# A one-layer vision tower on eight cores: weight loads on a second queue, PSUM banks reassigned, and a new order of work

**Profile.** How to read it: one execution, slowest core, us unless ns; L and a number is a source line. 1 busy time by engine, 2 the same in 40 slices (tenths; PEclk the granted TensorE clock), 3 DMA queues, 4 the chain that set the end, 5 groups by cost and what they waited for, 6 DMA issues and landing times.

```text
span 105.7 us, 2485 instructions; the slowest of 8 cores (101.8 to 105.7 us)
## 1 busy us (share of the span) xinstructions
PE 94.4 (89%) x949; PEld 87.6 (83%) x949; DVE 70.3 (66%) x221; ACT 48.4 (46%) x118; POOL 44.1 (42%) x54
## 2 busy tenths in 40 slices
PE   5997979399988999999999999989899999999840
PEld 5996969299987999996998899979799978786620
DVE  0047485668079938459575478999999884872880
ACT  0727452456286053965736422111539646594100
POOL 4000002060877919594629924899483430000000
PEclk9999999966999999999999999999999999999996
DMA  2999999899920000000000000000000000000284
GB/s 66 188 200 249 260 323 214 227 235 264 347 84 0 3 0 6 3 0 0 0 6 0 0 0 0 0 9 0 0 0 3 6 0 0 0 6 0 58 246 151
DMA packets 4955, 8.34 MB, mean 79 GB/s; under 512 B 480, under 2 KB 4064, under 8 KB 4944
## 3 DMA queue, kind: packets, MB, share of 16 engines
q1 hardware_dynamic: 4944, 8.20, 28.5%
HBM read 6.99 MB, written 1.20 MB: 77 GB/s over the span
## 4 chain that ended last, share of the span: by engine, by line
PE 39%; DMA 20%; DVE 17%; POOL 7%; ACT 5%; issue 4%; SPq 2%; DVEq 0%; ACTq 0%; POOLq 0%
PE bank L1026 35%; DMA x_raw<-in_x 20%; PE bank L1192 3%; POOL x_lo L381 3%; POOL rstd L389 2%; DVE h L863 2%; DVE st L707 2%; DVE spec_lo L730 2%; DVE h L766 2%; POOL slot_norm L429 2%; DVE x_lo L686 1%; ACT L581 1%; SPq L346 1%; SPq L353 1%; ACT x_hi L475 1%
## 5 line engine op out<-in xcount | busy, mean ns | idle before, releaser
L1026 PE MATMUL bank<-w_tok_hi,x_hi 128*98 128x192 f32 x96 | 24.3, 268 | 4.2 <-DVE x_lo L686 2.2
L1026 PE MATMUL bank<-w_tok_lo,x_hi 128*98 128x192 f32 x96 | 23.5, 260 | 0.0
L1026 PE MATMUL bank<-w_tok_hi,x_lo 128*98 128x192 f32 x96 | 23.5, 260 | 0.0
L1026 PEld LDWEIGHTS bank<-w_tok_hi,x_hi 128*98 128x98 f32 x96 | 16.0, 172 | 5.1 <-DVE x_lo L686 2.6
L1026 PEld LDWEIGHTS bank<-w_tok_lo,x_hi 128*98 128x98 f32 x96 | 15.9, 173 | 0.0
L1026 PEld LDWEIGHTS bank<-w_tok_hi,x_lo 128*98 128x98 f32 x96 | 15.9, 173 | 0.0
L1026 PE MATMUL bank<-w_tok_hi 128*98 128x192 f32 x97 | 15.6, 277 | 0.0
L389 POOL TENSOR_TENSOR rstd<-var,neg_halves 98x2 f32<-98x2 f32 (+1 forms) x7 | 5.2, 746 | 18.5 <-issue 15.9
L1026 PE MATMUL bank<-w_p,mix 96*98 96x192 f32 (+1 forms) x64 | 11.9, 328 | 0.5 <-DVE h L766 0.5
L1026 PEld LDWEIGHTS bank<-w_tok_hi 128*98 128x98 f32 x97 | 11.2, 164 | 0.9 <-issue 0.9
L413 POOL TENSOR_TENSOR u_spec<-v_own,v_cross 98x384 f32<-98x384 f32 x8 | 8.7, 1089 | 6.5 <-DVE v_own L752 3.7
(11 more groups left out here) (113 smaller groups left out, 210.2 us busy)
## 6 DMA issues: line engine op xcount, KB each, us to landing
x_raw<-in_x SPq DMA_DIRECT2D x5, 588.0 KB, 13.3
x_raw<-in_x SPq DMA_DIRECT2D x9, 196.0 KB, 6.6
out<-h SPq DMA_DIRECT2D x8, 147.0 KB
w_tok<-in_w_tok SPq DMA_DIRECT2D x3, 192.0 KB, 5.4
pack<-in_pack SPq DMA_DIRECT2D x1, 514.0 KB, 13.9
pack<-in_pack SPq DMA_DIRECT2D x1, 428.8 KB, 15.5
w_p<-in_w_p SPq DMA_DIRECT2D x1, 192.0 KB, 13.4
pack<-in_pack SPq DMA_DIRECT2D x1, 162.0 KB, 10.8
```

What stands on the lines that cost most here:

```text
L1026: return nc.tensor.matmul(dst, lhsT, rhs, start=start, stop=stop)
```

**Old kernel.**

| what | before |
|---|---|
| device time, median of 3 | 107.54 us (107.4 to 108.06) |
| profiled execution: its time | 107.56 us |
| profiled execution: span of the slowest core (core 3) | 105.7 us |
| spans of the 8 cores | 101.8 to 105.7 us |
| busy share of the span: TensorE, VectorE, ScalarE, GpSimd | 89%, 66%, 46%, 42% |
| read from HBM, written | 6.99 MB, 1.20 MB |
| chain that ended last: TensorE, DMA, VectorE, GpSimd, ScalarE | 39%, 20%, 17%, 7%, 5% |

**Computes.**

```python
h = patches(x) @ tok_W + tok_b                       # 196 tokens of 768 values -> 192
a = layernorm(h)
z = softmax(a @ W_A, over tokens)                    # 12 heads
V = (a @ W_V) split in heads
h = h + (circular correlation of z and V over tokens, / N) @ W_proj + b_proj
X = layernorm(h)
Xn = X / (|X| + eps);  sp = slots / (|slots| + eps) * scale
logits = Xn @ sp                                     # 8 experts x 4 slots
D = softmax(logits, over tokens);  C = softmax(logits, over slots)
Xt = D^T @ Xn                                        # 32 slot inputs
H = gelu(Xt @ W_down + b_down);  Yt = H @ W_up + b_up
out = h + C @ Yt
```

**Change tried.** The embedding's three weight loads are issued by ScalarE at the start of its program; SyncE issues the patches without them. The bias of the embedding comes from HBM already repeated over 128 rows. The inverse transform writes bank 7 instead of bank 0; the softmax and coefficient work that had banks 6 and 7 shares bank 6; the second feed-forward group uses banks 6 and 0; the last two images' embeddings both use bank 0. The fixed order of work on all four compute engines is different: on TensorE the first forward transform comes before the embedding of image 4, the second group's down projection before the first group's up projection, and the 97 `keep_warm` products are placed otherwise; at the start there are 5+1+2+2 warm-up products instead of 8+2+1+1, and three waits are gone between them.

```diff
-        I, J = bank[0], bank[1]
+        J, I = bank[1], bank[7]
-        S = bank[6:8]
-        F = (A, S)
+        S = bank[6]
+        F = (A, (S, E[0]))
+        def embed_bank(n):
+            return E[n % 2] if n < IMAGES - 2 else E[0]
...
 SyncE:
-            for j, ks in enumerate(CHUNKS):
-                sp.dma_start(w_tok[:, ks, :], w_tok_in[:, ks, :]).then_inc(s_wtok[j], 16)
+            for j in range(NCH):
                 load_chunk(0, j)
...
-            sp.dma_start(b_tok[:, :],
-                         tok_b.rearrange("(o e) -> o e", o=1).to_broadcast([128, DIM])).then_inc(s_btok, 16)
+            sp.dma_start(b_tok[:, :], tok_b).then_inc(s_btok, 16)
...
 GpSimd:
             rstd(0)
             sums(0)
+            value_weights_low()
+            patches_low(5)
             rstd(1)
-            patches_low(5)
             rstd(2)
-            value_weights_low()
...
 ScalarE:
+            for j, ks in enumerate(CHUNKS):
+                act.dma_start(w_tok[:, ks, :], w_tok_in[:, ks, :]).then_inc(s_wtok[j], 16)
             act.wait_ge(s_fill, 1)
             tok_weights_high(0)
...
 VectorE (start of the embedding and the first layernorm):
+            patches_low(6)
             moments(2)
+            moments(3)
+            embedded(4)
             shift(1)
-            embedded(3)
-            embedded(4)
+            square_slots()
             shift(2)
-            stats1(3)
-            moments(3)
+            embedded(5)
             stats1(4)
-            patches_low(6)
...
 TensorE:
-                after(pe, s_h, n - 1)
+                after(pe, s_h, n - 1 if n < IMAGES - 1 else n)
...
-                if n == 0:
-                    pe.wait_ge(s_h, IMAGES)
                 pe.wait_ge(s_u, n + 1)
...
-            warm_up(8)
+            warm_up(5)
             pe.wait_ge(s_wtok[0], 16)
-            warm_up(2)
-            pe.wait_ge(s_xc[0][0], 16)
-            warm_up(1)
-            pe.wait_ge(s_whi, 1)
             warm_up(1)
             first_chunk(0)
+            warm_up(2)
             first_chunk(1)
+            warm_up(2)
             first_chunk(2)
...
             embed(3)
+            forward(0)
             embed(4)
             embed(5)
-            forward(0)
             embed(6)
...
             inverse(6)
-            keep_warm(1, before_combine=True)
+            keep_warm(9, before_combine=True)
             project(5)
...
             expert_down(0)
-            keep_warm(3, before_combine=True)
+            turn_slots(1)
             turn_combine(0)
-            keep_warm(3, before_combine=True)
-            turn_slots(1)
+            keep_warm(4, before_combine=True)
+            expert_down(1)
+            expert_up(0)
             turn_combine(1)
             keep_warm(4, before_combine=True)
-            expert_up(0)
-            expert_down(1)
             combine(0)
```

More of the change, by code:

```diff
@@ L448, in _ @@
             rstd(5)
+            slot_roots()
             sums(4)
-            slot_roots()
             sums(5)
@@ L460, in _ @@
             crossed(5)
+            crossed(6)
             roots(0)
-            crossed(6)
             crossed(7)
@@ L508, in heads_exp @@
                 after(act, s_zn, k)
-                nc.scalar.activation(z_e[:, :], S[0][0:QH, 0:TOK], ACT.Exp, bias=z_m[:, 0:1],
+                nc.scalar.activation(z_e[:, :], S[0:QH, 0:TOK], ACT.Exp, bias=z_m[:, 0:1],
                                      accum_out=z_m[:, 1:2]).then_inc(s_zexp, 1)
@@ L513, in soft_out @@
                 act.wait_ge(s_zturn, k + 1)
-                nc.scalar.copy(z_t[:, :, :], halves_of(S[1], HALF, QH)).then_inc(s_zt, 1)
+                nc.scalar.copy(z_t[:, :, :], S[0:HALF, TOK:TOK + 2 * QH].rearrange("p (c k) -> p c k", c=2)).then_inc(s_zt, 1)
             def coefs(k):
                 act.wait_ge(s_cf, k + 1)
-                c = S[0][0:HALF, 0:3 * QH].rearrange("p (k b h) -> p k b h", k=3, b=QI)
+                c = S[0:HALF, 0:3 * QH].rearrange("p (k b h) -> p k b h", k=3, b=QI)
                 nc.scalar.copy(coef[k][:, 0:3, :, :], c)
@@ L603, in _ @@
             chunk_high(2, 2)
-            load_table(ACT.Exp, 0)
             patches_high(3)
             normed(0)
+            load_table(ACT.Exp, 0)
+            value_weights_high()
             patches_high(4)
-            value_weights_high()
             patches_high(5)
+            spectra_high(0)
             patches_high(6)
@@ L613, in _ @@
             normed(2)
-            spectra_high(0)
+            normed(3)
             spectra_high(1)
-            normed(3)
             spectra_high(2)
@@ L619, in _ @@
             values_out(0)
+            values_out(1)
             normed(4)
@@ L622, in _ @@
             normed(6)
-            values_out(1)
             values_out(2)
@@ L631, in _ @@
             spectra_high(6)
+            values_out(4)
             coefs(0)
-            values_out(4)
+            values_out(5)
             spectra_high(7)
-            values_out(5)
             values_out(6)
@@ L647, in _ @@
             mixed_sine(6)
+            mixed_sine(7)
             unit(0)
             unit(1)
-            mixed_sine(7)
             unit(2)
+            unit(3)
             turned_units(0)
-            unit(3)
             turned_units(1)
-            unit(4)
             turned_units(2)
             turned_units(3)
+            unit(4)
             logits_out(0)
@@ L671, in _ @@
             load_table(ACT.Gelu, 1)
+            slots_out(1)
             gelu(0)
             combine_out(0)
-            slots_out(1)
+            gelu(1)
+            y_out(0)
             combine_out(1)
-            y_out(0)
-            gelu(1)
             y_out(1)
@@ L699, in embedded @@
                     dve.wait_ge(s_btok, 16)
-                nc.vector.tensor_tensor(h[:, n, :, :], halves_of(E[n % 2], HALF, DIM),
+                nc.vector.tensor_tensor(h[:, n, :, :], halves_of(embed_bank(n), HALF, DIM),
                                         b_tok[0:HALF, :].unsqueeze(1).to_broadcast([HALF, 2, DIM]),
@@ L734, in head_max @@
                 dve.wait_ge(s_zp, k + 1)
-                nc.vector.tensor_reduce(z_m[:, 0:1], S[0][0:QH, 0:TOK], AX.X, ALU.max, negate=True).then_inc(s_zmax, 1)
+                nc.vector.tensor_reduce(z_m[:, 0:1], S[0:QH, 0:TOK], AX.X, ALU.max, negate=True).then_inc(s_zmax, 1)
             def head_norm(k):
@@ L904, in _ @@
             chunk_low(1, 2)
+            stats1(0)
             chunk_low(2, 0)
-            stats1(0)
             chunk_low(2, 1)
             chunk_low(2, 2)
+            moments(0)
             embedded(1)
-            moments(0)
+            shift(0)
             patches_low(3)
-            shift(0)
+            embedded(2)
             stats1(1)
-            embedded(2)
+            patches_low(4)
+            stats1(2)
+            embedded(3)
+            stats1(3)
+            spectra_low(0)
             moments(1)
-            stats1(2)
-            patches_low(4)
+            patches_low(6)
             moments(2)
+            moments(3)
+            embedded(4)
             shift(1)
-            embedded(3)
-            embedded(4)
+            square_slots()
             shift(2)
-            stats1(3)
-            moments(3)
+            embedded(5)
             stats1(4)
-            patches_low(6)
-            embedded(5)
             shift(3)
             stats1(5)
-            patches_low(7)
[L931 to L937, removed]
+            embedded(6)
+            stats1(6)
+            moments(4)
+            spectra_low(1)
+            moments(5)
+            patches_low(7)
+            spectra_low(2)
+            spectra_low(3)
             shift(4)
             shift(5)
-            spectra_low(2)
-            spectra_low(3)
+            scale_slots()
             embedded(7)
-            scale_slots()
             stats1(7)
             moments(6)
+            spectra_low(4)
             head_max(0)
-            spectra_low(4)
             shift(6)
@@ L952, in _ @@
             own_products(0)
+            spectra_low(7)
             own_products(1)
-            spectra_low(7)
             own_products(2)
@@ L958, in _ @@
             head_norm(1)
+            own_products(3)
+            mixed_sums(1)
             residual(0)
-            own_products(3)
+            own_products(4)
+            mixed_sums(2)
             stats2(0)
-            mixed_sums(1)
-            own_products(4)
+            residual(1)
             own_products(5)
-            mixed_sums(2)
-            residual(1)
+            mixed_sums(3)
             stats2(1)
+            residual(2)
             moments2(0)
-            mixed_sums(3)
+            mixed_sums(4)
             own_products(6)
-            residual(2)
+            residual(3)
+            stats2(2)
+            mixed_sums(5)
             own_products(7)
-            mixed_sums(4)
-            stats2(2)
-            residual(3)
+            residual(4)
             stats2(3)
```

(96 more changed lines are left out.)

**After the run.** The edit saved 3.8% of the run time.

The kernel after took 103.69 us in the median of 4 runs (102.46 to 104.22), beside 107.47 us for the kernel before (4 runs, 106.63 to 108.06). The ratio is 0.9616, with a 95% interval of 0.9501 to 0.973: faster, by 3.8 us at the medians. The profiled execution took 104.22 us with a span of 102.4 us on core 3. This one core was 2.3 us above the next longest, and the ratio leaves that execution out.

The account below looks back on a forecast made before the run. Loads and splitting their data were taken to set the pace for the first 28 us, TensorE the limit later. Gains of 0.2, 0.6, 0.2, 0.1 and 0.3 us, less 0.3 us, gave 106.4 us, range 104.3 to 108.5.

Parts of the forecast that it names:

- The second queue may bring 0.2 us: At the start: embedding weights on a second issuing queue start the first chunks some tenths earlier, little reaching the last patches; 0.2 us.
- The change moves no fewer bytes and the DMA share is above 0.9, so the loads gain next to nothing: First 28 us: loads set the pace, bytes unchanged, DMA share above 0.9 nearly throughout, so little of an earlier start survives.
- The forward transform fills a hole for 0.6 us: TensorE holes from 18 to 22 us, 1.8 us in sum: the first forward transform before the fifth image's embedding gains 0.6 us.
- image 6's earlier subtraction gives 0.1 us: Seventh image's subtraction, earlier on VectorE, ahead of a 0.3 us TensorE wait between 32 and 34 us: gains 0.1 us.
- Fewer drops of the clock give 0.2 us: TensorE's four microseconds at clock 0.52 and 0.63: up to 1.7 us could return, but patches land at 25 us; 0.2 us.
- The second group's down projection ahead of the first group's up projection gives 0.3 us: At the end, where gelu to vector work to TensorE takes 1.40 us of mixed products: the reordering gains 0.3 us.
- Dummy products and reordered vector work cost 0.3 us in the middle, between 66 and 92 us: Between 66 and 92 us: dummies and reordered vector work take 0.3 us off the summed gain.
- The strongest way to the other side, 108.6 us by a middle third that costs 2 us: Middle third, VectorE and TensorE alternating: worse order costs 2 us, giving 108.6 us; slower by over 1% was given 0.20.

**Why the prediction was wrong.**

The time was forecast at 106.4 us, between 104.3 and 108.5 us, as 1.1 us less than before; it came out at 103.69 us, 3.8 us less. The direction was right, the size was not.

**The main cause** of the gain is the new order of work with the reassigned banks: alone, with both changes to the loads undone, it took 104.29 us beside 107.17 us for the kernel before, ratio 0.9736 (0.967 to 0.9803), or 2.8 us. The prediction's terms for the order sum to 0.9 us (0.6 + 0.2 + 0.1 + 0.3 - 0.3), and this is where most of the miss lies. The second cause is the bias read from 128 rows in HBM instead of one row read 128 times: alone it took 105.35 us, ratio 0.9825 (0.9746 to 0.9903), or 1.8 us; the prediction had no term for it. The product of the two, 0.9736 x 0.9825, is 0.9565, and the whole change measured 0.9616 (0.9501 to 0.973). Taken out of the kernel after, the bias rows cost only about 0.5 us (104.15 us), which the runs do not resolve.

- *The second queue may bring 0.2 us.* Issuing the embedding's weights from ScalarE alone measured a ratio of 1.0001 (0.9967 to 1.0036): nothing. The Trainium skill, "DMA: Bandwidth & Descriptors", section "Issuing engines are not separate DMA queues", says that loads issued from several engines run on the same 16 DMA engines and that only issue time is saved; this run agrees.
- *The change moves no fewer bytes and the DMA share is above 0.9, so the loads gain next to nothing.* This step failed. The bytes are the same (6.99 MB read), the rate is not. The prediction read the DMA share as a limit reached, and passed over the 219 to 244 GB/s beside it in the kernel before; the same core had moved 330 GB/s from 14 to 16 us, at a share of 1.01. With one row read 128 times, 14 of 32 profiled cores fell to 39 to 68 GB/s between 10 and 12 us, before the bias landed; with 128 rows none of 32 fell under 253. A core with the dip came 3.1 us later to the inverse transform in the kernel with the order and banks alone, and the time is that of the slowest core. The slowest core of the kernel before did not have this dip, but one to 148 GB/s from 17 to 19 us; no core with 128 rows fell under 197 GB/s in any microsecond between 14 and 24 us.
- *The forward transform fills a hole for 0.6 us, and image 6's earlier subtraction gives 0.1 us.* The mechanisms were right and the sizes too small. Putting the old early order back into the kernel after, with the old start of TensorE, raised the ratio from 0.9616 to 0.9832, about 2.3 us (105.06 us; first inverse product at 54.7 us instead of 52.7 us). The terms were taken one by one. Moved alone beside the bias rows, the transform brought the first inverse product 0.8 us forward on the median core (in time 0.2 us by the ratios, 0.7 us by the medians, not resolved) and left TensorE a wait of 1.1 us for image 6's subtraction on core 7; in the kernel after, where VectorE's order is new too, core 6 has no such wait. The wait of 0.3 us in the trace of before was only what was left of it for a TensorE that came late.
- *Fewer drops of the clock give 0.2 us.* The traces have these drops, and on the slowest core they were worth more. In the profiled execution of the kernel before, four of the eight cores had 2 us at a granted clock of 0.50 to 0.52, each after a wait of TensorE of 1.8 to 2.3 us (core 2 waited 1.9 us and had none). With the queue alone one core had such a drop, and with the order and banks alone, or the bias rows alone, none had one between 4 and 34 us. On core 3, from 22 to 26 us, TensorE got through 31 products before and 51 after; at 0.08 us for one (25 in 2 us) the 20 products are about 1.6 us, an estimate from these rows. How much of the timed gain this is was not taken apart from the holes themselves.
- *The second group's down projection ahead of the first group's up projection gives 0.3 us.* Where it acts it gave 0.2 us: from ScalarE's table load ahead of the gelu to the end of the chain it is 9.6 us before and 9.4 us after, on every core. The stretch between the last inverse product and that load became as much longer (15.2 and 15.4 us on core 3), so from the last inverse product to the end nothing was won (27.9 and 28.0 us).
- *Dummy products and reordered vector work cost 0.3 us in the middle, between 66 and 92 us.* For the larger part the sign was wrong. The inverse stage became 1.3 us shorter (20.2 to 18.9 us on cores 0 and 3), and TensorE's two waits for VectorE in it, 0.5 us each, are gone. The nine dummy products ahead of one projection stand in it and cost nothing that shows. The chain of the kernel before has VectorE on it between 66 and 76 us, and the prediction did not follow the new order through it. Behind the stage the 0.2 us just named were lost.
- *The strongest way to the other side, 108.6 us by a middle third that costs 2 us,* did not come about. Its sum does not come out either: 2 us on top of 106.4 us are 108.4 us.

What stays open: the banks were never tried apart from the order. The later 1.3 us are seen in the traces of all cores, but the timed share of them is not resolved (ratios 0.9832 and 0.9825 with and without the new late order, both with the bias rows and the old early order). And why only some cores dip, in a pattern that changes from one profiled kernel to the next, is not explained; that the repeated read of one row is what slows the other loads follows from the edit that removes it, and how it does so was not looked into.

**What to carry to other kernels.**

A DMA share near 1 is not a rate: read GB/s beside it, core by core, and ask of every dip which transfer lands behind it; here it was a small one that read the same 768 bytes 128 times. Where the time is that of the slowest core, compare the cores before reading the chain of one of them. And when a hole is filled, ask at once whether the operands of what comes next are made in time: an engine that comes late shows only part of the wait that it will have once it comes early.

**What the runs showed of the hardware.**

The granted clock of the record did not tell all. In the kernel after, TensorE issued fewer warm-up products and waited at the start. Core 3 (first) and core 1 (second), some of the products between 5 and 10 us:

```profile
5.28 1.01 PE L1030 MATMUL bank<-warm 128*128 128x192 f32 x2 [0.58 <-DMA w_tok<-in_w_tok]
7.67 0.95 PE L1030 MATMUL bank<-w_tok_hi,x_hi 128*98 128x192 f32 x4 [1.39 <-ACT x_hi L481]
8.42 0.87 PE L1030 MATMUL bank<-w_tok_lo,x_hi 128*98 128x192 f32 x4
```

```profile
6.85 0.57 PE L1030 MATMUL bank<-w_tok_hi,x_hi 128*98 128x192 f32 x4 [1.39 <-ACT x_hi L481]
7.26 0.52 PE L1030 MATMUL bank<-w_tok_lo,x_hi 128*98 128x192 f32 x4
```

The same four products (w_tok_lo) took 0.87 us on one core and 0.52 us on the other. Between 10 and 14 us core 3 got through 21 products and core 1 through 48, both with a recorded clock of 1.00:

```profile
10.00:12.00 2.00, 2.00 (x10) 1.97 (x10) 1.45 (x3) 1.21 (x3) 0.00 (x0) 1.00 0.91 292
12.00:14.00 2.00, 2.00 (x11) 2.00 (x11) 0.00 (x0) 1.38 (x3) 0.00 (x0) 1.00 0.97 311
```

That fits the lower of the clock's two levels (1.2 and 2.4 GHz). In the kernel after with the bias read put back, the record gives core 6 a clock of 0.50 for one stretch of the same work, and it got through 12 products in 2 us:

```profile
8.00:10.00 2.00, 2.00 (x12) 2.00 (x11) 1.91 (x4) 1.81 (x5) 0.00 (x0) 0.50 0.92 268
```

Both cores of the kernel after waited 1.39 us for their first operands. Only core 3 had a wait of 0.58 us for its weights before that, between the warm-up products. The start makes up core 3's delay: its first real product came 0.8 us later than core 1's (7.67 and 6.85 us), it was through the first image's three chunks 3.8 us later (at 15.25 and 11.49 us), and its first inverse product was at 55.5 us, the others' at 52.1 to 53.1 us. The Trainium skill, "TensorE: Matmul & The Clock Gate", section "Seeing it yourself", warns that the clock's trace events have been seen to be unreliable; the product times here agree. The start of this kernel, with 5+1 warm-up products ahead of the first real one where 12 stood before, seems therefore exposed on a core whose first weights land late (ScalarE, which makes the first operands, could start its table load at 5.30 us on core 3 and at 4.48 us on core 1). This rests on one core's trace; no run changed the start by itself.

The dip in the load rate was larger than the transfer behind it would suggest: a load of 96 KB (128 rows of 768 bytes) from one row went with two microseconds at 39 to 68 GB/s in 14 of 32 cores, where the others had 185 to 350 GB/s.
